# Quantised attention: three ring banks and one output bank in place of two and two

**Profile.** How to read it: one execution, slowest core, us unless ns; L and a number is a source line. 1 busy time by engine, 2 the same in 40 slices (tenths; PEclk the granted TensorE clock), 3 DMA queues, 4 the chain that set the end, 5 groups by cost and what they waited for, 6 DMA issues and landing times. The chain is left out here.

```text
span 10167.8 us, 124863 instructions
## 1 busy us (share of the span) xinstructions
PE 8448.0 (83%) x45542; PEld 4844.3 (48%) x45542; DVE 5775.6 (57%) x10917; ACT 4320.7 (42%) x7440; POOL 1953.8 (19%) x1777
## 2 busy tenths in 40 slices
PE   5888587968989889989996888889886989778787
PEld 1222255642333356546643444444343444577776
DVE  6878332136767456436525787756444666555554
ACT  3767231114555555336414676643121444433332
POOL 0100101200111011001101353330000111355554
PEclk9889677978999899999997998889786999888898
DMA  3321332221222000000000000000001322445454
GB/s 73 50 48 26 58 65 89 61 54 31 42 42 39 10 20 1 4 20 1 4 0 14 1 1 1 1 11 0 6 1 27 63 45 45 137 143 149 140 153 137
DMA packets 221461, 460.32 MB, mean 45 GB/s; under 512 B 51554, under 2 KB 87116, under 8 KB 219610
## 3 DMA queue, kind: packets, MB, share of 16 engines
q1 hardware_dynamic: 153289, 237.41, 11.7%
q0 software_dynamic: 67584, 215.02, 7.4%
HBM read 366.63 MB, written 71.33 MB: 43 GB/s over the span
## 5 line engine op out<-in xcount | busy, mean ns | idle before, releaser
L824 ACT ACTIVATE probs<-scores 128x1024 f32<-128x1024 f32 (+4 forms) x960 | 868.5, 937 | 897.8 <-PE scores L701 639.8
L915 DVE TENSOR_REDUCE row_max<-ring 128x1 f32<-128x512 f32 (+3 forms) x1792 | 1025.6, 627 | 251.7 <-PE ring L675 223.5
L701 PE MATMUL scores<-query_stack,key_stack 99*128 99x512 bf16 (+3 forms) x2816 | 856.9, 391 | 188.1 <-DVE levels L937 95.3
L3967 POOL DMA_INDIRECT r_got<-in_L_ffn_tables,r_index x768 | 767.9, 1000 | 789.8 <-PE r_psum_y L4024 391.6
L721 PE MATMUL outputs<-probs,head_values 128*32 128x512 f32 (+3 forms) x5632 | 766.7, 619 | 17.5 <-ACT probs L821 15.1
L821 ACT ACTIVATE probs<-levels,quant 128x1024 f32<-128x1024 uint8 x512 | 607.0, 1233 | 259.6 <-DVE levels L937 247.3
L675 PE MATMUL ring<-key_stack,query_stack 96*128 96x512 bf16 (+3 forms) x1792 | 610.5, 383 | 64.6 <-DMA key_stack<-normed_parts 40.8
L937 DVE TENSOR_SCALAR levels<-scores 128x1024 uint8<-128x1024 f32 x512 | 600.3, 1218 | 98.9 <-PE scores L701 95.1
L701 PEld LDWEIGHTS scores<-query_stack,key_stack 99*128 99x128 bf16 x2816 | 252.0, 103 | 720.5 <-DVE levels L937 305.8
L3785 DVE TENSOR_TENSOR_SCAN ssm_pre<-ssm_pre,added 128x1024 f32<-128x1024 f32 x256 | 570.9, 2270 | 31.8 <-ACT ssm_pre L3743 31.8
L4024 PE MATMUL r_psum_y<-r_diagonal,r_got 128*128 128x128 f32 x3072 | 446.2, 307 | 132.0 <-issue 77.7
(11 more groups left out here) (689 smaller groups left out, 16254.0 us busy)
## 6 DMA issues: line engine op xcount, KB each, us to landing
joined_heads<-heads_out SPq DMA_DIRECT2D x512, 32.0 KB, 2.0
expert_w<-in_L_ffn_w SPq DMA_DIRECT2D x16, 1024.0 KB
quant_parts<-parts SPq DMA_DIRECT2D x48, 256.0 KB, 5.3
query_stack<-quant_parts SPq DMA_DIRECT2D x48, 256.0 KB, 8.9
key_stack<-quant_parts SPq DMA_DIRECT2D x48, 256.0 KB, 8.3
query_stack<-cross_parts SPq DMA_DIRECT2D x48, 256.0 KB, 9.1
normed_parts<-parts SPq DMA_DIRECT2D x48, 256.0 KB, 5.2
query_stack<-normed_parts SPq DMA_DIRECT2D x48, 256.0 KB, 8.6
```

The lines of the kernel that those rows point to most:

```text
L701: last = nc.tensor.matmul(out[:, off:GROUP], keys, q_stack[0:rows, h, half * GROUP + off:(half + 1) * GROUP], start=True, stop=not edge)
L824: nc.scalar.activation(dst, s_ps[0:k_rows, 2 * (e % 2):2 * (e % 2) + 2, off:GROUP], ACT.Exp, scale=scale).then_inc(probs_ready, 1)
L915: nc.vector.reduce_max(row_max[:, i, qt, at:at + 1], src[:, 0:cols], AX.X).then_inc(ring_read, 1)
L3967: nc.gpsimd.indirect_dma_start(out=got[:, k % GOT_ROWS, :], out_offset=None, in_=io["L3_ffn_tables"], in_offset=bass.IndirectOffsetOnAxis( ...
```

**Timings so far.**

- time, median of 3 (lowest to highest): 10131.23 us (10120.65 to 10141.37)
- profiled execution: its own time: 10169.62 us
- profiled execution: span: 10167.8 us
- TensorE matmuls busy: 8448.0 us, 83%
- VectorE busy: 5775.6 us, 57%
- ScalarE busy: 4320.7 us, 42%
- quantised block: clips and exponentials run: 122.2 to 1033.2 us of the span
- stretch 700 to 1000 us: TensorE, VectorE, ScalarE busy: 255.13, 245.93, 217.45 us of 300
- stretch 700 to 1000 us: granted clock of TensorE: 0.90

**Computes.**

```python
def fake_quant(x, scale, zero_point):
    q = x / scale + zero_point
    q = jnp.clip(q, 0.0, QMAX)
    q = q + jax.lax.stop_gradient(jnp.round(q) - q)
    return (q - zero_point) * scale
B, S, E = x.shape
H = 16
D = E // H
x_q = fake_quant(x, s_act_qkv, zp_act_qkv)
...
qkv = jnp.einsum('bse,fe->bsf', x_q, Wq) + b_qkv
...
attn = jnp.einsum('bhsd,bhtd->bhst', q, k) / jnp.sqrt(jnp.float32(D))
attn = fake_quant(attn, s_attn, zp_attn)
attn = jax.nn.softmax(attn, axis=-1)
out = jnp.einsum('bhst,bhtd->bhsd', attn, v)
out = out.transpose(0, 2, 1, 3).reshape(B, S, E)
out_q = fake_quant(out, s_act_proj, zp_act_proj)
...
return jnp.einsum('bse,fe->bsf', out_q, Wp) + b_proj
```

**Patch.** The choice of three ring banks and one output bank is made for every mode that has its own keys, and no longer only for those that look for maxima. Of the four modes "normed" and "causal" had it already and "cross" keeps two and two, so only the quantised mode changes. The eight PSUM banks (four for scores) are all used before and after. The number of instructions of each engine and their order are the same; the waits change.

```diff
     ring_kinds = ("project", "vproj", "vars", "spread", "max", "turn", "sums", "normal", "out", "out_mean", "out_var", "out_spread")
     stage_pieces = 1 if cross else HALVES * FC
-    ring_banks, out_banks = (3, 1) if maxed and own else (2, HALVES)
+    ring_banks, out_banks = (3, 1) if own else (2, HALVES)
```

**Effect.** Run time went up by 0.53%.

| | before | after |
|---|---|---|
| median of 10 (lowest to highest), us | 10143.07 (10120.65 to 10162.47) | 10195.86 (10165.11 to 10220.24) |
| ratio to before, 95% interval | | 1.0053 (1.0039 to 1.0067) |
| quantised block, first to last clip, in the profile, us | 122.2 to 1031.9: 909.7 | 121.6 to 1080.9: 959.3 |
| profiled span, us | 10167.8 | 10205.4 |

The kernel became 0.53% slower, 53 us at the medians. The quantised block alone is 49.6 us longer. The rest of the span, which the change does not touch, cannot be read that finely from one execution: it was 9258.1 and 9239.5 us in two profiles of the kernel before, and 9246.1 and 9217.9 us in two of the kernel after.

A forecast was written before the change was run, and what follows sets the result against it. In the quantised layer VectorE, ScalarE and TensorE were taken to alternate with hardly any slack, so delaying TensorE lengthens it. 10131 + 26 (boundary waits) - 5 (third ring bank) = 10152 us, range 10130 to 10172.

The forecast's parts named there:

- The mechanism at the boundary: Quantised layer, between halves: first values matmul waits for ScalarE's copy, so sums and VectorE's reciprocal come 1.05 us later.
- The sum of that term: Quantised layer's half boundaries: 28 x 1.05 is 29 us at most, 22 x 1.05 is 23 us; 26 us taken.
- The gain from the third ring bank: Quantised layer: returns only TensorE's waits for ring readers, largest row 8.4 us, 10 times; 5 us taken back.
- The waits for projections: Quantised layer: VectorE's 28.1 us of waiting for projections is mostly their own matmul time, which stays.
- The way to the other side: Scores and levels buffers absorb later values matmuls, third bank halves projection waits: 8 us loss, 18 gain, about 10121 us.

**Why the prediction was right in direction and too small in size.**

The kernel became slower by 0.53% (ratio 1.0053, 95% interval 1.0039 to 1.0067; 10143.07 to 10195.86 us). The prediction was 10152 us, 21 us slower than the 10131 us it started from, with a range up to 10172, so the way was right and the size was not. The main cause is the wait for one copy. The block works in halves of 512 queries. The values product of a half adds up in an output bank of PSUM, ScalarE copies that bank to SBUF, and from the copy TensorE makes the sums (the denominators of the softmax), for which VectorE waits. With one output bank, TensorE may not start the next half's values product until ScalarE has copied the last half out of that bank, at 28 boundaries of the quantised block. With one output bank and the old two ring banks the kernel was just as slow (1.0056 times before); with the copy one exponential earlier, and the change otherwise in place, it was back at 1.000 (0.999 to 1.001), and the block at 909.8 us against 909.7 us before and 959.3 us after the change.

- The mechanism at the boundary, right: the prediction moved the values matmul behind the copy and the sums with it, and put VectorE's extra wait there at 1.05 us. At the boundary that it read, the wait went from 0.77 to 1.79 us, 1.02 us more.
- The sum of that term, somewhat small: 28 boundaries were taken as 26 us, a number chosen between 22 and 28 times 1.05 us. VectorE's wait for the sums grew from 32.1 to 63.8 us, by 31.7 us. It grew at 25 halves, at 17 of them by 0.7 to 1.1 us and at eight, where TensorE ran at its low clock close by, by 1.4 to 2.3 us.
- The step that failed: the prediction priced a wait of TensorE as its length alone. It said nothing of TensorE's clock. The same matmuls were busy 31 us longer (772.7 to 803.9 us) at a mean granted clock of 0.87 where it had been 0.90, and VectorE waited 20.6 us more for the scores, which TensorE makes and VectorE clips. When the waits were filled with matmuls that nothing reads, on a kernel with one output bank and two ring banks, VectorE's wait for the sums stayed (65.2 and 65.4 us), the clock rose from 0.87 to 0.93, and the block fell from 958.2 to 928.5 us. So idle time of TensorE was paid a second time, through the clock. The Trainium skill, "TensorE: Matmul & The Clock Gate", Part 1, "What's actually happening", says that the throttled clock is the default and activity releases it; by that rule the trace agrees, in direction: 0.93 with the waits filled, 0.87 with them idle.
- The gain from the third ring bank, taken as 5 us, was not there: the block took 958.2 us without it and 959.3 us with it. The row of 8.4 us, read as waits of TensorE for the readers of the ring, was of its weight loads (PEld) and not of its matmuls: it is the 5.9 and 2.5 us of the two rows below, from the waits of the kernel before (122 to 1033 us). No row of that view has a matmul waiting for a reader of the ring, so no time of the matmuls was there for a third bank to return.

```profile
PEld ring L636 <- DVE norm_squares L871: 5.9, 7, 0.8
...
PEld ring L730 <- DVE norm_squares L871: 2.5, 3, 0.8
```

- The waits for projections, right as far as the rows go: the prediction took VectorE's wait for projections as mostly the projections' own time, which stays. It went from 28.1 to 23.2 us with three ring banks, and to 24.5 us with one output bank and the old two.
- The way to the other side, by the buffers of scores and levels taking up the delay, did not happen. VectorE was already waiting for TensorE at the boundary, and its wait grew by the whole 1.02 us there. ScalarE, which stands behind VectorE, waited longer for it too: 284.7 us where it had been 247.3.

The Trainium skill, "Perfetto Trace Analysis", "Matmuls", advises that independent groups of matmuls rotate through different PSUM banks, so that the reading of one overlaps the next group. The trace agrees for the output bank where the copy comes late: taking the rotation away there cost 49.6 us of the block. With the copy one exponential earlier the block took 909.8 us without the rotation. For the ring, a third bank beside the two gave nothing that could be measured.

How the 49.6 us divide into wait and clock is settled only roughly. VectorE's two rows give 31.7 us of longer waits at the boundary, part of them at the low clock too, and 20.6 us of longer waits for scores; the run with the filled waits took 30 us off the block, but it also lifted the clock above the 0.90 of before.

**What to carry to other kernels.**

Before a bank is taken from one use to give it to another, look at each use for the instruction that frees the bank and for the one that wants it next: here the copy ended 0.16 us after the values product that now had to follow it, and that product is 1.07 us long. Where another engine already waits for TensorE at that place, as VectorE did here, the whole shift is lost, and the idle time can be paid again through TensorE's clock. Moving the freeing instruction earlier in its engine's list was worth about as much here as the second bank: 10146.75 us with one bank and the early copy, 10148.05 us with two and the late one.

**What the runs showed of the hardware.**

The granted clock over the block followed how idle TensorE was. It was 0.90 and 0.91 in two profiles before, with 137 us of idle time in the block; 0.87 in two profiles after, with 155 and 156 us, most of the new waits being of 1.3 us; and 0.93 with these waits filled, with 129 us. At the low clock the eight values matmuls took 1.94 us in place of 1.06 us. A kernel whose TensorE is given useless work in such a wait measured the same as the kernel before, and 0.6% faster than the one with the idle waits (10143.27 against 10204.56 us).
